# A hybrid block pipelined over five engines: the first two, the middle and the last two steps with task orders and PSUM uses of their own

### What is the reference?

```python
# attention, per head, 16 query heads over 4 key heads of 64 columns
def step(carry, inp):
    Hkk, Hkv = carry
    qt, kt, vt, gt = inp
    d = jnp.exp(gt)[..., None, None]
    Hkk = d * Hkk + kt[..., :, None] * kt[..., None, :]
    Hkv = d * Hkv + kt[..., :, None] * vt[..., None, :]
    xq = qt
    for _ in range(N_CHEB):
        xq = qt - CHEB_DAMP * jnp.einsum('bhk,bhkl->bhl', xq, Hkk)
    ot = jnp.einsum('bhk,bhkv->bhv', xq, Hkv)
    return ((Hkk, Hkv), ot)
...
x = x + attention(layernorm(x))   # QKV product, 4-tap convolution and silu ahead of the scan
x = x + ffn(layernorm(x))         # sigmoid(xr @ Wr) * (relu(xk @ Wk)**2 @ Wv), x mixed with the token before
x = x + ssm(layernorm(x))         # in-projection, 4-tap convolution, decaying scan of 64 states, gate, out-projection
x = x + ffn(layernorm(x))
```

### What was edited?

The ten steps' common list is replaced by three: one for steps 0 and 1, one for steps 2 to 7, one for steps 8 and 9. Each has its own order of tasks on every engine, and its own order of bank uses. Every use of PSUM keeps one bank for the whole kernel, but many uses move to another bank. Step boundaries shift: in the middle list each step begins with the scores of the block one back. No task is added, dropped or resized. The bank tables (those of the first and last steps are left out) and the new frame:

```diff
-BANK_USES = [
-    [(0, "bz"), (0, ("qkv", 1)), (0, ("qkv", 2)), (1, ("A2", 3)), (0, ("gbc", 0)), (0, ("mask", 0)), (2, ("v", 4)),
-     (0, ("Hs1", 0))],
-    [(1, ("S3", 0)), (1, ("A1", 2)), (1, ("S1", 3)), (1, ("S2", 3)), (2, "out"), (1, ("Hs1", 3)), (0, ("qkv", 4)),
-     (0, ("gbc", 1)), (0, ("mask", 1)), (0, ("S1", 0)), (0, ("A1", 0))],
-    [(1, ("S2", 0)), (2, ("r", 2)), (1, ("S1", 2)), (0, "gate"), (1, ("S2", 2)), (2, ("in", 3)), (1, ("O", 2)),
-     (0, ("qkv", 5)), (2, ("r", 4))],
-    [(1, ("O", 0)), (2, ("v", 2)), (2, ("xt", 3)), (2, ("in", 1)), (2, ("in", 2)), (1, ("A2", 2)), (1, ("bc", 0)),
-     (2, ("k", 4)), (0, ("Hs0", 0))],
-    [(1, ("Hs1", 1)), (1, ("S3", 1)), (1, ("O", 1)), (2, ("y", 0)), (0, ("qkv", 3)), (0, ("kt", 1)), (0, ("vt", 1)),
-     (0, ("gbc", 2)), (0, ("mask", 2))],
-    [(1, ("S1", 1)), (1, ("S2", 1)), (0, "xt1"), (1, ("A1", 3)), (2, ("y", 1)), (1, ("Hs0", 3)), (1, "ms"),
-     (0, "gcol"), (1, ("bc", 1)), (1, "wo")],
-    [(1, ("A2", 0)), (2, ("in", 0)), (1, ("Hs1", 2)), (2, "bu"), (1, ("S3", 2)), (1, ("S3", 3)), (0, ("kt", 0)),
-     (2, ("xt", 4)), (0, ("gbc", 3)), (0, ("mask", 3))],
-    [(2, ("xt", 2)), (1, ("A1", 1)), (2, ("k", 2)), (1, ("Hs0", 1)), (1, ("A2", 1)), (0, ("qkv", 0)),
-     (1, ("Hs0", 2)), (1, ("O", 3)), (0, ("vt", 0)), (1, ("bc", 2)), (1, ("bc", 3))],
+FIRST_USES = [
...
+STEADY_USES = [
+    [(2, ("k", 2)), (2, ("v", 2)), (0, ("qkv", 1)), (1, ("S3", 3)), (1, ("O", 3)), (0, ("gbc", 0)), (0, ("mask", 0))],
+    [(1, ("S1", 0)), (1, ("Hs0", 0)), (1, ("Hs1", 1)), (1, ("A1", 2)), (1, ("S1", 3)), (0, ("qkv", 2)), (2, "out"),
+     (0, ("kt", 1)), (0, ("gbc", 1)), (0, ("mask", 1))],
+    [(1, ("O", 0)), (2, ("in", 3)), (1, ("O", 2)), (1, ("Hs0", 3)), (0, ("qkv", 3)), (0, ("qkv", 5)), (2, ("r", 4))],
+    [(1, ("Hs1", 0)), (0, "xt1"), (1, ("S3", 1)), (2, ("in", 1)), (2, ("in", 2)), (1, ("A2", 2)), (1, ("bc", 0)),
+     (2, ("k", 4))],
+    [(2, ("xt", 2)), (1, ("S3", 0)), (0, "gate"), (1, ("O", 1)), (1, ("S2", 3)), (0, ("vt", 1)), (0, ("gbc", 2)),
+     (0, ("mask", 2))],
+    [(1, ("A2", 0)), (2, ("r", 2)), (1, ("S1", 2)), (1, ("S2", 2)), (1, ("A1", 3)), (2, ("y", 0)), (1, "ms"),
+     (0, ("qkv", 4)), (0, "gcol"), (1, ("bc", 1)), (1, "wo")],
+    [(1, ("A1", 0)), (1, ("S2", 0)), (1, ("A1", 1)), (1, ("S2", 1)), (0, "bz"), (2, ("xt", 3)), (1, ("Hs1", 2)),
+     (2, "bu"), (1, ("S3", 2)), (1, ("Hs1", 3)), (0, ("kt", 0)), (0, ("gbc", 3)), (0, ("mask", 3))],
+    [(3, ("v", 4)), (1, ("S1", 1)), (1, ("Hs0", 1)), (1, ("A2", 1)), (0, ("qkv", 0)), (2, ("in", 0)),
+     (1, ("Hs0", 2)), (2, ("y", 1)), (1, ("A2", 3)), (0, ("vt", 0)), (2, ("xt", 4)), (1, ("bc", 2)), (1, ("bc", 3))],
+]
+
+LAST_USES = [
...
 def bank_places():
 
     places = {}
-    for b, uses in enumerate(BANK_USES):
-        k = 0
-        for step in range(NBLK + LAG):
-            for lag, use in uses:
-                if 0 <= step - lag < NBLK:
-                    places[use, step - lag] = b, k
-                    k += 1
+    for b in range(8):
+        uses = [(n, use) for n, use in FIRST_USES[b]]
+        for step in range(LAG, NBLK):
+            uses += [(step - lag, use) for lag, use in STEADY_USES[b] if step >= lag]
+        uses += LAST_USES[b]
+        for k, (n, use) in enumerate(uses):
+            places[use, n] = b, k
     return places
 
 
 PLACE = bank_places()
-BANK = {use: b for b, uses in enumerate(BANK_USES) for _, use in uses}
+BANK = {use: b for (use, _), (b, _) in PLACE.items()}
...
 
-        def blocks(engine, step):
-
-            for n in range(NBLK + LAG):
+        def run(first_steps, step, last_steps):
+
+            first_steps()
+            for n in range(LAG, NBLK):
                 step(n)
-
-        def at_work(n):
-
-            return [0 <= n - d < NBLK for d in range(LAG + 1)]
+            last_steps()
...
```

```diff
+            def first_steps():
+                transposes("xt1", 0, xn1, 1)
+                gates(0)
+                qkv(0, 0)
+                qkv(2, 0)
+                qkv(1, 0)
+                qkv(3, 0)
...
             def step(n):
+                m, l = n - 1, n - 2
+                oldest, qo = n - 3, (n - 3) % BPS
+                s1(0, m)
+                if n > LAG:
+                    ffn_values(4, oldest)
+                a1(0, m)
+                new_state(0, m)
+                s2(0, m)
+                s1(1, m)
+                transposes(("xt", 2), l, xn, 2)
+                a2(0, m)
+                a1(1, m)
+                s3(0, m)
+                ffn_receptance(2, l)
+                s2(1, m)
+                ffn_keys(2, l)
+                o(0, m)
+                new_state(1, m)
+                ffn_values(2, l)
+                transposes("xt1", n, xn1, 1)
+                s1(2, m)
+                a2(1, m)
+                a1(2, m)
+                gates(n)
+                s3(1, m)
+                qkv(0, n)
+                qkv(1, n)
+                transposes(("xt", 3), l, xn, 3)
+                s1(3, m)
+                ssm_in(1, l)
+                ssm_in(0, l)
+                s2(2, m)
+                o(1, m)
+                new_state(2, m)
+                ssm_in(2, l)
+                ssm_in(3, l)
+                a2(NC - 2, m)
+                ssm_b(l)
+                a1(NC - 1, m)
+                qkv(2, n)
+                s3(NC - 2, m)
+                ssm_c(l)
+                s2(NC - 1, m)
+                o(NC - 2, m)
+                ssm_out(l)
+                a2(NC - 1, m)
+                new_state(NC - 1, m)
+                s3(NC - 1, m)
+                qkv(3, n)
+                o(NC - 1, m)
+                kv_transposes("kt", kT, 1, 1, n)
+                kv_transposes("kt", kT, 0, 1, n)
+                head_means(m)
+                kv_transposes("vt", vT, 0, 2, n)
+                spread("gbc", g3, 0, n)
+                qkv(4, n)
+                spread("gbc", g3, 3, n)
+                transposes(("xt", 4), l, xn, 4)
+                qkv(5, n)
+                spread("gbc", g3, 1, n)
+                kv_transposes("vt", vT, 1, 2, n)
+                pe.wait_ge(*o_var.at(m, 8))
+                spread("bc", sc3, 0, m)
+                decay_columns(n)
+                spread("bc", sc3, 2, m)
+                ffn_receptance(4, l)
+                spread("bc", sc3, 3, m)
+                spread("bc", sc3, 1, m)
+                spread("gbc", g3, 2, n)
+                add_mask(0, n)
+                ffn_keys(4, l)
+                add_mask(1, n)
+                add_mask(2, n)
+                add_mask(3, n)
+                attention_out(m)
+
+            def last_steps():
+                s1(0, 7)
...
+                transposes(("xt", 4), 6, xn, 4)
+                spread("bc", sc3, 2, 7)
+                pe.wait_ge(*o_var.at(7, 8))
+                spread("bc", sc3, 0, 7)
+                spread("bc", sc3, 1, 7)
+                ffn_receptance(4, 6)
+                spread("bc", sc3, 3, 7)
+                ffn_keys(4, 6)
+                attention_out(7)
+                ffn_values(4, 6)
+                transposes(("xt", 2), 7, xn, 2)
+                ffn_receptance(2, 7)
+                ffn_keys(2, 7)
+                ffn_values(2, 7)
+                transposes(("xt", 3), 7, xn, 3)
...
```

```diff
+                m, l = n - 1, n - 2
+                q, qm, ql = n % BPS, m % BPS, l % BPS
+                ffn_act(2, l)
+                x_out(n)
+                gate_exps(n, q)
+                xf_out(3, l)
+                raw_out(0, n, q)
+                ssm_raw(0, l)
+                o_out(0, m)
+                ssm_raw(1, l)
+                ssm_silu(0, l)
+                ssm_silu(1, l)
+                ssm_gate(0, l)
+                ssm_gate(1, l)
+                raw_out(1, n, q)
+                ssm_bu(l)
+                keep_halo(halo3, raw3, qm, m, conv3.at(m, 0))
+                o_out(1, m)
+                raw_out(2, n, q)
+                o_out(NC - 2, m)
...
+                exp_spread(1, n)
+                exp_spread(2, n)
+                exp_spread(3, n)
+                ffn_act(4, l)
+                silu_out(4, n)
+                silu_out(5, n)
+                exp_mask(0, n)
+                exp_mask(1, n)
+                exp_mask(2, n)
+                exp_mask(3, n)
+                ffn_in(2, m, qm)
+
...
```

```diff
+                m, l = n - 1, n - 2
+                q, qm, ql = n % BPS, m % BPS, l % BPS
+                oldest, qo = n - 3, (n - 3) % BPS
+                decay_diff(3, m)
+                decay_diff(0, m)
+                decay_diff(1, m)
+                decay_diff(2, m)
+                attention_residual(l, ql)
+                dve.wait_ge(*exp_m.at(m, 4))
+                weigh("S1", 0, 0, m)
+                dve.wait_ge(*drained("wo", l))
+                norm_stats(2, l, xres[:, ql % 2])
+                if n > LAG:
+                    ffn_out(4, oldest, qo)
+                correct("A1", x1, 0, m)
+                add_state(0, 0, m, qm)
```

(389 more changed lines are left out.)

649 lines of the change are left out of this document (236 added, 413 removed), and 18 rows, old and new, of tables (FIRST_USES, LAST_USES).

### What did one profiled run look like?

How to read it: one execution, slowest core, us unless ns; L and a number is a source line. 1 busy time by engine, 2 the same in 40 slices (tenths; PEclk the granted TensorE clock), 3 DMA queues, 4 the chain that set the end, 5 groups by cost and what they waited for, 6 DMA issues and landing times.

```text
span 871.5 us, 19329 instructions; the slowest of 8 cores (865.7 to 871.5 us)
## 1 busy us (share of the span) xinstructions
PE 772.4 (89%) x7792; PEld 631.1 (72%) x7792; DVE 654.8 (75%) x1421; ACT 385.0 (44%) x835; POOL 350.4 (40%) x313
## 2 busy tenths in 40 slices
PE   4679889998999989998999999998999999977754
PEld 3547767887788867877787877887788777856543
DVE  3766886798968997799968997798969986563232
ACT  3843472438425471529335652638235651421121
POOL 3156235533552435433553435443554335430010
PEclk9769989999999999999999999998999999998686
DMA  8300000000000000000000000000000000000000
GB/s 229 98 1 2 2 1 15 2 2 1 26 2 2 2 13 14 2 2 2 24 2 2 1 25 3 2 2 1 26 2 2 2 13 2 2 1 13 0 1 12
DMA packets 9655, 12.00 MB, mean 14 GB/s; under 512 B 2144, under 2 KB 7776, under 8 KB 9312
## 3 DMA queue, kind: packets, MB, share of 16 engines
q1 hardware_dynamic: 9568, 10.77, 4.3%
HBM read 8.67 MB, written 2.10 MB: 12 GB/s over the span
## 4 chain that ended last, share of the span: by engine, by line
PE 52%; DVE 26%; ACT 13%; issue 4%; POOL 2%; SPq 1%; DMA 1%; DVEq 1%; POOLq 0%
PE bank L463 7%; PE bank L451 7%; DVE y L1081 7%; PE bank L593 7%; PE bank L468 7%; PE bank L405 4%; PE bank L481 4%; PE bank L624 3%; DVE mixed L1217 3%; PE bank L559 3%; PE bank L570 2%; PE bank L581 2%; ACT M L854 2%; DVE Pb L1164 2%; PE bank L615 2%
## 5 line engine op out<-in xcount | busy, mean ns | idle before, releaser
L1081 DVE SCALAR_TENSOR_TENSOR y<-raw,w_conv,y 128x256 f32<-128x256 f32 x288 | 147.0, 578 | 2.5 <-ACT y L810 2.5
L1518 POOL TENSOR_TENSOR Hst<-Hst,expG 128x1024 f32<-128x1024 f32 x32 | 64.2, 2007 | 140.3 <-PE bank L468 78.2
L463 PE MATMUL bank<-Pb,kv 64*64 64x256 f32 x768 | 103.5, 389 | 3.7 <-DVE Pb L1164 3.3
L1164 DVE TENSOR_TENSOR Pb<-bank,M 128x512 f32<-128x512 f32 x96 | 65.6, 684 | 33.4 <-PE bank L451 25.4
L1484 POOL TENSOR_TENSOR x2E<-x,expG 128x512 f32<-128x512 f32 x32 | 43.0, 1345 | 98.4 <-DVE x L1171 98.4
L463 PEld LDWEIGHTS bank<-Pb,kv 64*64 64x64 f32 x768 | 46.2, 133 | 44.4 <-issue 21.2
L451 PE MATMUL bank<-x,kT 128*128 128x256 f32 x256 | 68.0, 394 | 4.4 <-DVE x L1171 4.4
L873 ACT ACTIVATE xfT<-bank 128x512 f32<-128x512 f32 x24 | 14.5, 604 | 124.2 <-PE bank L371 124.2
L1183 DVE TENSOR_TENSOR Hst<-bank,Hst 128x512 f32<-128x512 f32 x60 | 39.1, 683 | 38.8 <-POOL Hst L1518 33.7
L405 PE MATMUL bank<-xT_hi,w_qkv_lo 128*128 128x256 f32 x192 | 61.6, 321 | 4.7 <-ACT y L810 3.3
L1446 POOL TENSOR_TENSOR ln_rs<-ln_ve,half_neg 128x2 f32<-128x2 f32 x40 | 30.0, 750 | 87.8 <-DVE ln_ve L1043 87.8
(11 more groups left out here) (176 smaller groups left out, 1810.1 us busy)
## 6 DMA issues: line engine op xcount, KB each, us to landing
xin<-in_x SPq DMA_DIRECT2D x8, 256.0 KB, 2.8
out_x<-xres SPq DMA_DIRECT2D x8, 256.0 KB, 2.2
w_o<-in_w_o SPq DMA_DIRECT2D x1, 1024.0 KB, 8.6
w_in<-in_w_in SPq DMA_DIRECT2D x1, 1024.0 KB, 9.8
expG<-in_w_qkv SPq DMA_DIRECT2D x3, 256.0 KB, 5.5
oT<-in_w_qkv SPq DMA_DIRECT2D x3, 256.0 KB, 6.0
w_out<-in_w_out SPq DMA_DIRECT2D x1, 512.0 KB, 9.8
M<-in_head_rows SPq DMA_DIRECT2D x1, 384.0 KB, 7.2
```

What stands on the lines that cost most here:

```text
L463: mm = pe.matmul(psum(use)[hs, p * REP * CT:(p + 1) * REP * CT], kv[hs, p, t, m, :], Pb[hs, Pi, p * REP:(p + 1) * REP, :], start=p == 0, s ...
L1081: dve.scalar_tensor_tensor(acc[:, e, :], src[:, first + e, i:i + BT], weights[:, tile + e, i:i + 1], acc[:, e, :], ALU.mult, ALU.add).then ...
L1164: dve.tensor_tensor(Pb[:, i], psum(use)[:].rearrange("s (i t) -> s i t", i=NT), M[:, :, t * CT:(t + 1) * CT], ALU.mult).then_inc(free_sem( ...
L1518: pool.tensor_tensor(Hst[:, (t + 1) % 2], Hst[:, t % 2], dec, ALU.mult).then_inc(h_decayed.sem, 1)
```

### How fast was the old version?

| | |
|---|---|
| time, median of 2 runs | 872.6 us (872.41 to 872.8) |
| the profiled execution: its own time | 873.32 us |
| its span, slowest core (the 8 cores lie at 865.7 to 871.5) | 871.5 us |
| TensorE matmul busy | 772.4 us (89%) |
| TensorE weight load busy | 631.1 us (72%) |
| VectorE busy | 654.8 us (75%) |
| ScalarE busy | 385.0 us (44%) |
| GpSimd busy | 350.4 us (40%) |

### Did it help?

Run time went up by 2.2%.

The changed kernel took 891.4 us, the kernel before 872.1 us beside it: a ratio of 1.0224, with a 95% interval of 1.0213 to 1.0236. It is slower by 19 us, where 11 us less had been forecast. The profiled execution took 891.38 us; its slowest core spans 889.6 us, the eight cores 886.7 to 889.6.

The account below looks back on a forecast made before the run. The prediction took TensorE to bound the middle and chains through other engines the two ends. From 872.6 us it took 9 for the middle, 1 for the head and 1.5 for the tail: 861.1, forecast 861 us, range 847 to 875.

Parts of the forecast that it names:

- The middle would gain 9 us: Middle steps: 12.1 us of TensorE waits go, 3 us of new waits come, net 9 us gained.
- the 3 us for new waits: Middle, over six steps: estimated cost of the first SSM projection sharing the first QKV tile's bank, and similar new waits.
- The three named waits: Middle: waits of decay spread, FFN keys and first scores should go with their bank or place, together 12.1 us.
- 5.7 us of the decay spread: Middle: the decay spread's wait behind the drain of the fourth norm's transposes should go, 5.7 us in 6.
- 3.5 of the FFN keys: Middle: the FFN keys' wait behind a correction in the same bank should go, 3.5 us in 7.
- 2.9 of the first scores: Middle: the first scores' wait behind the last of the four masked drains should go, 2.9 us in 5.
- strongest slow case, 882 us: Reversed QKV products delay the head about 4 us; new shared banks cost 3 us a step over six; near 882 us.
- The ends would gain 2.5 us: Head: third QKV product no longer waits 3.29 us, 1 us gained net; tail: last block's chain keeps its order, 1.5 gained.

### Why was the prediction wrong?

The main cause of the 19 us is the order of VectorE's and ScalarE's middle lists: long groups stand ahead of the small task that TensorE needs next. With three tasks moved up (the SSM gate ahead of the second silu, the second scores of chunk 3 ahead of the 12 SSM taps, those of chunk 4 ahead of the gate sums and the third convolution) and everything else of the change kept, the cores spanned 868.9 us in the median, against 868.4 before and 888.2 with the change. The time was 871.4 us, in one execution, against 872.1 and 891.4.

- *The middle would gain 9 us: 12.1 us of waits removed, 3 us of new ones.* It lost 21.1 us. The step that failed is the 3 us for new waits. They were counted from the bank table alone, at one bank that the first SSM projection shares with the first QKV tile; that place shows no wait. The real ones come from the order of the lists: TensorE waited 17.9 us, 6 times 2.98, for the SSM gate's drain and the second scores of chunk 3, both of which stand behind the last SSM tap; 7.2 us for weighed scores in place of 2.4; and 14.3 us for the split output scales in place of 5.5. That is 31.5 us more, where 3 had been put down. The bank of the longest wait held the same two uses, one right behind the other, in the kernel before. The Trainium skill's "PSUM — Partial Sum Buffer", under "Engine vs sequencer instructions", says that the queues of ScalarE and VectorE are strictly first in, first out. The trace agrees: in one step of the changed kernel the gate's input was complete by 477.4 us and its drain began at 479.66, right behind the second silu.
- *The cause takes both engines.* With the SSM gate alone moved ahead of the second silu the span fell by 7.0 us, with the second scores of chunk 3 alone moved ahead of the taps by 0.9 (inside the spread), with both by 12.7. In one step of the changed kernel the scores were ready 0.69 us ahead of the wait's end, which the gate's drain set, so moving the scores pays only once the gate is moved. The 12 SSM taps ahead of both took 8.32 us there, where two groups of six had taken 5.03 in the kernel before. How much of the wait is their longer time and how much the order alone stays open; with the three tasks moved up the taps were as long (8.31 us), and the loss was gone.
- *The three named waits would go.* They went: 5.7 us of the decay spread, 3.5 of the FFN keys and 2.9 of the first scores. But the first bought nothing. It was the decay spread behind the drain of the fourth norm's transposes, and it lay inside a longer chain, from the head means over ScalarE's root and VectorE's split to the spread of the output scales. That chain sets the time. TensorE in the kernel before, head means, decay spread, scale spread:

```profile
492.83 1.97 PE L537 MATMUL bank<-expG,head_mean 128*64 128x128 f32 x32 [0.62 <-ACT expG L861]
...
499.64 0.38 PE L434 MATMUL bank<-g,head_rows 96*128 96x256 bf16 x2 [0.95 <-ACT xfT L873]
...
501.49 0.61 PE L434 MATMUL bank<-sc,head_rows 96*128 96x256 bf16 x4 [0.27 <-DVE sc L1103]
```

In the changed kernel:

```profile
508.34 1.97 PE L569 MATMUL bank<-expG,head_mean 128*64 128x128 f32 x32 [0.62 <-ACT expG L1000]
...
517.05 0.38 PE L466 MATMUL bank<-sc,head_rows 96*128 96x256 bf16 x2 [1.71 <-DVE sc L1301]
```

From the head means to the scale spread it is 8.66 us before and 8.71 after, and in each of the six middle steps 8.65 to 8.67 before and 8.70 to 8.71 after. The 0.95 us ahead of the decay spread are gone, and the wait at the scales grew from 0.27 to 1.71. A removed wait that another chain spans is not a gain; the 5.7 us should not have been in the sum.
- *The range.* It went up to 875 us, and its strongest slow case, 882 us, rested on a slower head and on 3 us a step for new shared banks. The head moved by 0.4 us, less than the cores of one kernel differ, and with the three tasks moved up and the new banks kept the time was that of before. So the right side was named with the wrong mechanism; that 2.98 us a step were waited is a coincidence.
- *The ends would gain 2.5 us.* The head lost 0.4, the last step and the tail gained 3.5: the sum is nearly right, though the head went the other way, and it is off the question.
- *What the prediction did not have: the clock.* Granted clock of TensorE by stretch in the changed kernel, in the step whose 2.98 us of waiting ended at 480.4 us (start and end, length, busy time by engine, granted clock, DMA):

```profile
452.00:477.40 25.40, 25.40 (x280) 21.62 (x280) 19.68 (x42) 11.26 (x24) 10.47 (x9) 1.00 0.01 1
477.40:480.40 3.00, 0.02 (x3) 0.05 (x2) 3.00 (x8) 1.28 (x3) 0.00 (x0) 0.94 0.00 0
480.40:484.00 3.60, 3.60 (x42) 2.83 (x44) 2.94 (x7) 1.71 (x6) 0.00 (x0) 0.57 0.02 5
```

Busy without a break ahead of the wait, TensorE had its full clock (the 2.4 GHz level); after 3 us of idling most of the next 3.6 us ran at the 1.2 GHz level, which costs 3.6 x (1 - 0.57), about 1.5 us in this step. Behind the same wait the matmuls were slow in four of the six steps of this core, and kept 1.08 and 1.13 us in the other two; TensorE's busy time in the six steps rose by 5.2 us, the rest of the 21.1 is idle time. With the gate alone moved ahead of the second silu the wait was 2.34 us on the core read, and the matmuls behind it were slow in two of the six steps, and the kernel gained 7.0 us where this wait had shrunk by 3.8.

### What carries over to other kernels?

When orders change on several engines, take each task that the busiest engine waits for, and read what stands ahead of it in its own engine's list, with durations; the table of buffers did not tell where the new waits would be. Before a wait is counted as a gain, look whether another chain runs over the same time: here the 5.7 us came back at TensorE's next wait. Where two engines hold a third to nearly the same moment, one undone alone says little (7.0 and 0.9 us here, 12.7 together), so run both alone and both together.

### What did the runs show of the hardware?

In the changed kernel the 12 SSM taps of a step, multiply-adds of the SSM's convolution on VectorE, took 8.32 us, though two groups of six had taken 2.46 and 2.57 us before. Nothing in them had changed. GpSimd was at work beside them:

```profile
472.18 2.04 POOL L1832 TENSOR_TENSOR Hst<-Hst,expG 128x1024 f32<-128x1024 f32 x1 [9.40 <-PE bank L500]
474.18 1.24 POOL L1820 TENSOR_TENSOR Kw<-kv,wlast 128x512 f32<-128x512 f32 x1
475.38 1.45 POOL L1798 TENSOR_TENSOR qE<-qT,expG 128x512 f32<-128x512 f32 x1
```

A tap takes 0.48 us in the median; the longest of the SSM taps took 2.135 us in the changed kernel and 0.591 before. In the step shown three taps, begun at 472.36, 474.42 and 475.62 us, took 2.13, 1.27 and 1.49 us, and each ended some 0.3 us after one of the three GpSimd operations. Their excess of some 3.4 us is more than the 2.98 us that TensorE waited behind the taps. Taken together the taps took hardly longer: those of the QKV convolutions fell from 147.0 to 129.5 us as the SSM taps rose from 40.1 to 59.8, and VectorE's busy time fell from 654.8 to 649.6. So the long taps moved to a place where TensorE waits. With the stretch of the lists around them put back in the old order on all engines the SSM taps took 40.1 us again. With the three tasks moved up and the rest of the change kept they still took 59.7 us, and the time was that of before, though TensorE then waited 1.09 us a step for a state addition behind them. How long the wait would be with the changed order and taps of 0.48 us, no run shows. The Trainium skill's "SBUF — State Buffer", under "Who interferes with whom", says that a VectorE instruction with two SBUF inputs, as a tap is, contends with a GpSimd instruction that reads SBUF, and that the later one blocks until the other is done. The durations agree with it; no run here took the GpSimd operations away, so it is not shown that they are the cause.
